# Second edge phase of a graph-attention kernel: three score tiles placed ahead of two groups of sums, and eight identity matmuls in a pause of TensorE

### What does this kernel compute?

```python
x_h = jnp.einsum('nf,hfc->nhc', x, weight)
alpha_src = jnp.sum(x_h * att_src[0], axis=-1)
alpha_dst = jnp.sum(x_h * att_dst[0], axis=-1)
alpha = jax.nn.leaky_relu(alpha_src[row] + alpha_dst[col], negative_slope=0.2)
alpha_max = jax.ops.segment_max(alpha, row, num_segments=num_nodes)
alpha = jnp.exp(alpha - alpha_max[row])
alpha = alpha / jnp.clip(jax.ops.segment_sum(alpha, row, num_segments=num_nodes)[row], 1e-16)
out = jax.ops.segment_sum(alpha[:, :, None] * x_h[col], row, num_segments=num_nodes)
```

### Which lines change?

Two edits in TensorE's part of a step. `keep_busy(n)` is called between the second sums and the own scores: it waits until VectorE has read all score tiles of step n and then issues eight matmuls of 512 columns of the bf16 identity into bank 0, whose result nobody reads. The first three score tiles of step n+1, with the wait for `turn1_read` ahead of them, move from behind the fourth sums to a place before the third sums.

```diff
+BUSY = 8
...
+            def keep_busy(n):
+
+                pe.wait_ge(S["max_read"], n * T1 + T1 + 3)
+                for _ in range(BUSY):
+                    pe.matmul(bank[0][:, :].rearrange("p (a n) -> p a n", a=4), ident_b[:, :],
+                              ident_b[:, :].unsqueeze(1).to_broadcast([128, 4, 128]), start=True, stop=True)
...
                     sums1(n - 1, before, 1)
+                keep_busy(n)
                 own_scores(n, slot)
                 if left >= 2:
                     turn_ad(n + 1, after, u + 1, 1 - par)
                     key_rows(later, 0, u + 2, par)
                 elif left == 1:
                     turn_ad(n + 1, after, u, par)
+                if left >= 1:
+                    pe.wait_ge(S["turn1_read"], u + (4 if left >= 2 else 3))
+                    scores_by_node(n + 1, after, range(3))
                 if had:
                     sums1(n - 1, before, 2)
                 if left >= 2:
...
                 if left >= 1:
-                    pe.wait_ge(S["turn1_read"], u + (4 if left >= 2 else 3))
                     for q in range(IPH1):
-                        scores_by_node(n + 1, after, range(q * SUB, (q + 1) * SUB))
+                        scores_by_node(n + 1, after, range(max(3, q * SUB), (q + 1) * SUB))
```

### What does the profiler show before the change?

One profiled execution on the slowest core, in us unless ns is written; L12 is line 12 of the kernel. 1 busy time (PEld: TensorE's weight loads), 2 busy tenths in 40 slices (PEclk: granted clock), 3 DMA queues, 4 the chain that ended last, 5 costly groups with the idle time before them and its releaser, 6 DMA issues.

```text
span 3037.6 us, 45373 instructions
## 1 busy us (share of the span) xinstructions
PE 1736.6 (57%) x9332; PEld 1252.8 (41%) x9333; DVE 2047.9 (67%) x7976; ACT 1079.2 (36%) x3425; POOL 1622.2 (53%) x1576
## 2 busy tenths in 40 slices
PE   1110066766666666413079864478788878874382
PEld 0000045554545444312055543355556656553351
DVE  5888577888887876876932244377777777778342
ACT  0000143443433433111111110377677767773120
POOL 0000355555555554788877777666556655650334
PEclk9555578888887877656577776588898888887596
DMA  3000123233332256500000002333233333882153
GB/s 84 11 0 1 58 72 82 77 81 79 79 80 77 77 71 68 120 7 2 2 3 3 2 3 39 96 88 85 78 85 84 88 83 83 84 79 56 35 175 113
DMA packets 164199, 188.97 MB, mean 62 GB/s; under 512 B 89142, under 2 KB 130592, under 8 KB 163961
## 3 DMA queue, kind: packets, MB, share of 16 engines
q0 software_dynamic: 66816, 141.22, 23.7%
q1 hardware_dynamic: 83702, 31.43, 4.3%
q10 hardware_dynamic: 13444, 13.93, 1.4%
HBM read 156.49 MB, written 28.88 MB: 61 GB/s over the span
## 4 chain that ended last, share of the span: by engine, by line
DVE 36%; PE 26%; issue 22%; POOL 5%; DVEq 5%; DMA 4%; SPq 2%; ACT 1%; POOLq 0%; ACTq 0%
PE bank L695 5%; DVE work L1586 5%; PE bank L731 4%; PE bank L876 3%; POOL work L575 2%; PE bank L839 2%; DVE acc_all L1596 2%; DVE work L1311 2%; SPq L374 1%; DVE bank L1443 1%; DVE work L1443 1%; DMA work<-table_gnn,work 1%; PE bank L909 1%; PE bank L966 1%; PE bank L766 1%
## 5 line engine op out<-in xcount | busy, mean ns | idle before, releaser
L575 POOL DMA_INDIRECT work<-table_gnn,work x496 | 504.7, 1018 | 728.9 <-DMA table_gnn<-rows 344.8
L560 POOL DMA_INDIRECT edges_by_src<-stage_pay,stage_pos x400 | 535.5, 1339 | 121.9 <-issue 115.5
L1586 DVE TENSOR_REDUCE work<-bank 125x4 f32<-125x512 f32 x496 | 305.7, 680 | 126.6 <-PE bank L779 123.4
L731 PE MATMUL bank<-work 128*125 128x257 f32 x992 | 319.7, 492 | 106.2 <-DVE work L1522 106.2
L731 PEld LDWEIGHTS bank<-work 128*125 128x125 f32 x992 | 242.5, 251 | 183.3 <-DVE work L1522 130.9
L1034 ACT ACTIVATE work<-bank 128x1 f32<-128x1 f32 (+5 forms) x675 | 161.4, 280 | 420.7 <-PE bank L823 149.0
L714 PE MATMUL bank<-acc_all,work 125*128 x992 | 218.7, 319 | 142.5 <-DVE work L1443 135.2
L599 POOL DMA_INDIRECT rows<-table_gnn,work x176 | 176.6, 1003 | 136.7 <-PE bank L695 77.0
L1443 DVE CUSTOM_DVE_ANT_0 bank<-work,bank 128x256 f32<-128x256 f32 x496 | 211.1, 426 | 34.2 <-ACT work L1034 18.9
L775 PE MATMUL bank<-work,ident_n 125*125 125x512 bf16 x496 | 207.6, 418 | 36.8 <-DVE work L1586 36.8
L1050 ACT ACTIVATE work<-iota_row,work 128x125 f32<-128x125 f32 x496 | 150.3, 386 | 216.9 <-DVE work L1417 216.9
(11 more groups left out here) (470 smaller groups left out, 4176.9 us busy)
## 6 DMA issues: line engine op xcount, KB each, us to landing
work<-table_gnn,work POOLq DMA_INDIRECT x656, 2.9
x_by_expert<-work ACTq DMA_DIRECT2D x1, 7168.0 KB, 23.7
tmp_all<-x_by_expert SPq DMA_DIRECT2D x14, 512.0 KB, 5.0
y_by_expert<-work SPq DMA_DIRECT2D x14, 512.0 KB, 3.2
edges_by_src<-stage_pay,stage_pos POOLq DMA_INDIRECT x400, 2.6
table_gnn<-rows ACTq DMA_DIRECT2D x1, 3295.9 KB
table_gnn<-rows ACTq DMA_DIRECT2D x1, 3137.2 KB
x_rows<-in_x_dram SPq DMA_DIRECT2D x1, 3125.0 KB
```

Of the source, the lines that this page charges most:

```text
L560: pool.indirect_dma_start(out=buckets[which], out_offset=bass.IndirectOffsetOnAxis(ap=stage_pos[par][:, c:c + 1], axis=0), in_=stage_pay[p ...
L575: pool.indirect_dma_start(out=far0[slot][:, j, 0:S0], out_offset=None, in_=table0, in_offset=bass.IndirectOffsetOnAxis(ap=ebuf0[slot].bitc ...
L731: mm = pe.matmul(bank[6 + k][0:BN, 0:S0], hot_w[:, j, :], far0[slot][:, j, 0:S0], start=(jj == 0), stop=(jj == SUB - 1))
L1586: dve.tensor_reduce(tile_max[slot % 2][:, j, :], bank[(slot * T1 + j) % 3][0:BN, :].rearrange("p (h e) -> p h e", h=H), AX.X, ALU.max).the ...
```

### How fast was the old version?

| | |
|---|---|
| time, median of 3 | 3025.09 us |
| profiled execution, its own time | 3039.35 us |
| its span | 3037.6 us, mean granted TensorE clock 0.752 |
| busy: TensorE, VectorE, ScalarE, GpSimd | 57%, 67%, 36%, 53% |
| 2000 to 2200 us (second edge phase): TensorE, VectorE, ScalarE, GpSimd | 159.40, 152.03, 138.40, 117.47 us of 200; clock 0.87 |
| 2200 to 2400 us | 162.28, 154.32, 150.15, 122.37 us of 200; clock 0.88 |
| VectorE's wait for score tiles, 2000 to 2400 us | 59.2 us in 15 waits |
| TensorE's wait for the maxima (L1554), 2000 to 2400 us | 41.9 us in 15 waits |

### Faster or slower?

Run time went up by 0.84%.

The change made the kernel slower: 3055.16 us median of 4 runs (3051.52 to 3060.06) against 3028.74 us for the kernel before (4 runs on the same chip), a ratio of 1.0084 with a 95% interval of 1.0057 to 1.011. The forecast was 2992 us.

A forecast was written before the change was run, and what follows sets the result against it. The prediction took the mutual waiting of VectorE and TensorE in the second edge phase as the bound. About 1.1 us per step over 30 steps gives 33 us: 3025 - 33 = 2992 us, 8 in 10 between 2962 and 3022.

The forecast's parts named there:

- TensorE and VectorE wait for each other and set the end, the others have slack: Second edge phase, step of about 27.4 us: VectorE and TensorE wait in turn and set the end; GpSimd and ScalarE have slack.
- With the clock kept up the move and the filler bring 1.5 us a step: Second edge phase at full clock: fourth tile read at 2180.2 instead of 2182.5, 2.3 us less, counted as 1.5 per step.
- The terms of the sum itself: TensorE after ScalarE's copy: tiles 3 x 0.45 us, third sums 2.0, key rows 0.4, fourth sums 2.0, fourth tile 0.6.
- With the clock as it was, no gain: Clock down to about 2178: moved tiles paid for at half speed, fourth tile read at 2182.7, no gain.
- The eight matmuls fit into the pause and delay nothing: TensorE's 3.21 us pause: eight identity matmuls at about 0.22 us each, 1.7 us, fit and delay nothing.
- They make the half-clock stretch shorter or absent in most steps: After the eight matmuls 1.4 us idle, then short work up to 2173.2; half-clock stretch shorter or absent in most steps.
- dated the half clock too late, from 2172.4: In the examined step before the change, TensorE runs at 0.50 from 2172.4, so the third sums take 3.83 us.
- The strongest way to the other side,: Clock falls under the tiles too, eight matmuls take 3.4 us and delay own scores; 0.7 us lost per step, 3046; slower 0.07.

### Why was the prediction wrong?

The forecast was 2992 us, and the change took 3055.2 us. The main cause is that the move put a wait for ScalarE's copy and three tiles ahead of TensorE's two remaining groups of sums, which are the path to the fourth tile. This costs 0.8 us a step even at full clock: with TensorE's pauses filled by identity matmuls (14 in the long one, 3 after the own scores), so that most steps keep it, the kernel took 2977.9 us in the old order and 3000.9 us with the tiles moved (and 3 more matmuls in the new wait). In the new order the eight matmuls also lost their effect on the clock: with them alone the kernel took 2993.4 us and had 2.7 us of half clock a step, with them and the move 3055.2 us and 7.2 us, and with the move alone 3047.7 us and 6.8 us, beside 3029 to 3034 us and 6.6 us for before.

An estimate from these rows: in the old order 5.7 us less half clock (6.6 to 0.9 us) made a step 1.9 us shorter (26.8 to 24.9), about 0.34 us for each. The 4.5 us between 2.7 and 7.2 are then worth 1.5 us a step, and with the 0.8 us of the order 2.3 us, or 69 us in 30 steps; measured were 62 us.

- **TensorE and VectorE wait for each other and set the end, the others have slack:** right for the first two. Of two steps at full clock, the one in the new order read its fourth tile 0.78 us later, and steps at full clock are 0.8 us longer there in the mean. ScalarE's slack did not hold in the new order: TensorE waited for its copy in each of the 28 steps of the changed kernel, 1.0 us in the mean.
- **With the clock kept up the move and the filler bring 1.5 us a step:** this is the first step that failed. I set the new order at full clock (fourth tile read at 2180.2 in the trace of before) against the old order at half clock (2182.5) and took the difference for the change's. It contains what the old order gains from a full clock as well. Held at full clock, the old order takes 24.0 us a step and the new one 24.8: the clock brings everything, and the move costs 0.8 us. The terms of the sum itself were fair: with all pauses filled three tiles took 1.40 us where I had 1.35, and the two groups of sums 1.97 and 2.02 where I had 2.0 each. What was missing was the same sum for the old order, in which VectorE waits only 1.55 us for its first tile. In so short a wait three reductions of 0.62 us bring at most 1.86 us, and they had to be paid with 2.64 us ahead of the sums.
- **With the clock as it was, no gain:** right for a single step. In one with 6.8 us of half clock the fourth tile was read 17.9 us after the start of the maxima, as before. Over all steps it was too kind: the move alone lost 0.4 us each (27.27 against 26.83 us), and the kernel took 3047.7 us against 3032.4.
- **The eight matmuls fit into the pause and delay nothing:** right, 1.89 us in a pause of more than 3 us, with 1.5 us left idle. The Trainium skill, "TensorE: Matmul & The Clock Gate", section "Wait — 56ns, not 53.3ns?", gives 215.7 ns from one matmul of 512 columns to the next at full clock; the trace agrees, since 14 of the identity matmuls take 3.18 us and 8 take 1.89, which is 0.215 us for each one more.
- **They make the half-clock stretch shorter or absent in most steps:** this is the second step that failed, for the change as made: 7.2 us of half clock a step against 6.6 before. It held in the old order (2.7 us). I had seen the short work up to the copy, and did not count that the move lets TensorE stand still there once more, where before it went straight into dense sums. That wait put alone into the kernel with the eight matmuls took it from 2993.4 to 3066.6 us, with 5.5 us of half clock a step; three matmuls in the same wait of the whole change took it from 3055.2 to 3030.3 us, with 4.1 us. So the wait adds half clock, but how is not shown: in 21 of 28 steps of the changed kernel the clock had fallen before the wait began. I had also dated the half clock too late, from 2172.4; in that step of before the clock was at 0.50 from about 2171.5, ahead of the third sums:

```profile
2171.50:2172.40 0.90, 0.90 (x6) 0.70 (x6) 0.80 (x4) 0.00 (x0) 0.79 (x1) 0.50 0.43 101
```

- **The strongest way to the other side,** the clock falling under the tiles at 3046 us: this is nearly what happened (half clock under the tiles, 0.90 us from one to the next), but without its last part: the eight matmuls ran at full clock and did not push the own scores back. It had too small a chance.

The granted clock has two levels in these rows, 1.00 and 0.50 in whole stretches and between them only where a stretch holds a change. The Trainium skill, "TensorE: Matmul & The Clock Gate", section "What's actually happening", says that a gate sets this clock by how busy TensorE has been recently; the trace agrees in that identity matmuls whose result nobody reads changed it, from 6.6 to 2.7 us of half clock a step.

What stays open is how much of the last 7.5 us between the move alone and the whole change is real. Each was timed beside before in a set of runs of its own, at 1.0054 and 1.0084 of it, and the two intervals overlap. Open is also why, in the kernel with the eight matmuls alone, the same pauses left the clock up in one step and not in another.

### What carries over to other kernels?

Where a change touches the clock and the order of work at once, work out all four cases (old and new order, each at either level) and never set the new order at full clock against the old one at half. Filling a consumer's wait with early work pays only if what the producer puts off by it, waits included, is less than what the consumer is spared: here 2.64 us against 1.86. Filler matmuls that hold the clock in one order need not hold it in another: here one wait of about 1 us put behind them doubled the half clock (2.7 to 5.5 us a step). So look for every wait between the filler and the next long run of matmuls, and count the half clock over many steps, as one step does not tell.

### What did the runs show of the hardware that was not expected?

- The clock fell although no pause of TensorE was long. In the step shown of the whole change the two pauses behind the eight matmuls were 1.5 and 0.8 us with short matmuls between them, and the clock was at 0.50 from about 2161.9 to 2168.7.
- The pauses of one step do not tell whether the clock falls. In the kernel with the eight matmuls alone, one step had pauses of 1.47 and 0.46 us and stayed at 1.00, and another with pauses of 1.48 and 0.46 us and the same matmuls fell to 0.50, 6.7 us after the start of the maxima. 12 of its 28 steps stayed at 1.00.
- Of two kernels that differ by one wait of about 1.25 us in a step, one is 73 us slower, about twice what the wait itself adds up to in 30 steps (38 us).
- Filling the pauses of a 25 us step with 17 matmuls that compute nothing took the kernel from 3032.4 to 2977.9 us, the fastest of all runs here; over the stretch from 1940 to 2700 us the granted clock rose from 0.87 to 0.98 (before, then this kernel):

```profile
1940.00:2700.00 760.00, 610.19 (x4156) 454.45 (x4155) 583.38 (x1819) 546.80 (x1830) 453.49 (x454) 0.87 0.41 85
1940.00:2700.00 760.00, 692.79 (x4978) 487.99 (x4978) 631.65 (x1988) 581.38 (x1963) 465.87 (x468) 0.98 0.43 88
```
